# A mixture of experts: where TensorE reads the next tile's expert numbers

**Profiler page.** The page is one execution under the profiler, slowest core; times in us unless marked ns, Lnnn a source line. Parts: engine busy times, 40 slices in busy tenths (PEclk is TensorE's granted clock), DMA queues, the critical chain, the costliest instruction groups (busy, mean ns, idle before and its releaser), DMA issues. The chain is left out here.

```text
span 705.8 us, 22716 instructions
## 1 busy us (share of the span) xinstructions
PE 548.2 (78%) x8307; PEld 462.0 (65%) x8307; DVE 543.1 (77%) x1599; ACT 454.4 (64%) x1397; POOL 430.1 (61%) x852
## 2 busy tenths in 40 slices
PE   2788778989889879898798987986228887878882
PEld 1566566767677667676676766774228787878881
DVE  5689888888888987988878888786617677776772
ACT  3588586857767677686785867765216565666651
POOL 4061928777585675866757668547724656566663
PEclk9699899989989998998998999998559999999997
DMA  7988601110120110211112011011124444454420
GB/s 216 236 292 279 206 9 48 33 48 19 46 57 23 50 33 33 57 23 48 33 37 59 17 48 41 18 41 24 40 83 111 103 114 108 110 110 102 96 60 2
DMA packets 94286, 54.95 MB, mean 78 GB/s; under 512 B 48074, under 2 KB 90477, under 8 KB 94178
## 3 DMA queue, kind: packets, MB, share of 16 engines
q1 hardware_dynamic: 75882, 27.50, 17.3%
q0 software_dynamic: 5984, 13.13, 5.6%
q10 hardware_dynamic: 12312, 12.87, 5.5%
HBM read 17.78 MB, written 27.55 MB: 64 GB/s over the span
## 5 line engine op out<-in xcount | busy, mean ns | idle before, releaser
L765 ACT ACTIVATE pr<-bS,nmax 128x128 f32<-128x128 f32 x512 | 138.5, 379 | 59.9 <-DVE nmax L926 59.3
L685 POOL DMA_INDIRECT out<-ysum,rows x91 | 100.1, 1100 | 77.9 <-DVE ysum L1112 55.9
L926 DVE TENSOR_REDUCE nmax<-bS 128x4 f32<-128x512 f32 x128 | 81.9, 681 | 10.6 <-PE bS L1188 10.1
L1217 PE MATMUL bT<-ident,pr 128*128 128x128 f32 x512 | 75.8, 295 | 4.4 <-ACT pr L765 4.2
L672 POOL DMA_INDIRECT slots<-pay,slot x64 | 64.3, 1005 | 20.9 <-issue 19.7
L1099 DVE CAST staged<-staged 128x512 f16<-128x512 f32 x91 | 42.6, 468 | 43.6 <-ACT staged L843 39.5
L1217 PEld LDWEIGHTS bT<-ident,pr 128*128 128x128 f32 x512 | 64.4, 155 | 6.3 <-ACT pr L765 6.1
L1101 DVE TENSOR_TENSOR staged<-staged 128x512 f16<-128x512 f32 x91 | 63.0, 692 | 3.1
L843 ACT ACTIVATE staged<-bQ,bcols 128x128 f32<-128x128 f32 x124 | 35.3, 368 | 43.3 <-PE bQ L352 43.3
L627 POOL TENSOR_SCALAR ve<-mv 128x4 f32<-128x4 f32 x15 | 3.5, 233 | 75.9 <-DVE mv L967 75.8
L352 PE MATMUL bQ<-staged,experts 128*128 128x128 f16 x372 | 26.4, 222 | 28.0 <-issue 20.2
(11 more groups left out here) (272 smaller groups left out, 2077.7 us busy)
## 6 DMA issues: line engine op xcount, KB each, us to landing
slots<-blank ACTq DMA_DIRECT2D x5, 1496.0 KB, 6.9
rows<-slots SPq DMA_DIRECT2D x22, 264.0 KB
slots<-blank ACTq DMA_DIRECT2D x3, 1632.0 KB, 10.9
adj<-in_adj SPq DMA_DIRECT2D x32, 128.0 KB, 2.7
xs<-in_x SPq DMA_DIRECT2D x7, 512.0 KB, 7.5
staged<-slots SPq DMA_TRANSPOSE x91, 2.5
out<-ysum,rows POOLq DMA_INDIRECT x91, 2.5
staged<-in_L_ffn_W SPq DMA_DIRECT2D x1, 1024.0 KB
```

Source lines behind the costliest of these rows:

```text
L685: nc.gpsimd.indirect_dma_start(flat, bass.IndirectOffsetOnAxis(rows[i // SET % SETS][:, i % SET, D:D + 1].bitcast(U32), 0), ysum[k][:, :], ...
L765: last = nc.scalar.activation(pr[l][r][:, j, a, :], bS[j][:, a * T:(a + 1) * T], ACT.Exp, bias=nmax[l][r][:, j, a:a + 1])
L926: nc.vector.tensor_reduce(nmax[l][r][:, j, :], bS[j][:, :].rearrange("p (a k) -> p a k", k=T), axis=AX.X, op=ALU.max, negate=True).then_in ...
L1217: last = nc.tensor.transpose(bT[j][:, a * T:(a + 1) * T], pr[l][r][:, j, a, :], ident[:, :])
```

**Old kernel.**

| | before |
|---|---|
| time, median of 3 runs | 707.91 us (707.79 to 708.9) |
| time of the profiled execution | 707.56 us |
| its span in the profile | 705.8 us |
| TensorE matmul, busy | 548.2 us (78%) |
| TensorE weight load, busy | 462.0 us (65%) |
| VectorE, busy | 543.1 us (77%) |
| ScalarE, busy | 454.4 us (64%) |
| GpSimd, busy | 430.1 us (61%) |
| TensorE matmul, busy in 600 to 620 us | 16.62 of 20 us, granted clock 1.00 |

**Task.**

```python
gate_scores = x @ Wg + bg
_, idx = jax.lax.top_k(gate_scores, K)                      # K = 2 of E = 8
mask = jax.nn.one_hot(idx, E, dtype=x.dtype).sum(axis=-2)
...
h = jax.nn.gelu(jnp.einsum('td,edh->teh', xf, W1) + b1[None], approximate=False)   # D 128, H 256
y = jnp.einsum('teh,ehd->ted', h, W2) + b2[None]
out = jnp.einsum('ted,te->td', y, mf)
```

**Modification.** The reading of the numbers and the eight addresses of the first products become a function of their own. It is called for tile 0 ahead of the loop, and then for tile i + 1 between the first products of tile i and the second products of tile i - 2. Before, it stood at the head of `first`. The ten addresses of the second products stay at the head of `second`.

```diff
-                def first(i):
+                def address(i):
                     chosen[i] = numbers(ENGINE.PE, held, i)
                     for e in chosen[i]:
                         for k, c in W1:
                             pe.to_reg(e * EXPERT_BYTES + experts_at + k * 2 * HID + c * 2 * P + 2 * (P - 1))
+
+                def first(i):
                     pe.wait_ge(xr_in[i % LOADS], 16 * (i // LOADS + 1))
                     if i >= 3:
                         pe.wait_ge(H_gelu, i - 2)
...
+                address(0)
                 for i in range(TILES + BEHIND):
                     if i < TILES:
                         first(i)
+                    if i + 1 < TILES:
+                        address(i + 1)
                     if i >= BEHIND:
                         second(i - BEHIND)
```

**Outcome.** Change in run time: +0.52%.

The kernel became slower: 712.29 us after (median of 7 runs, 711.78 to 714.02), 709.69 us before (median of 7 runs, 707.79 to 710.71), ratio 1.0052 with a 95% interval of 1.0037 to 1.0067. The ratio on record is not simply that of the two medians, which differ by 2.60 us (1.0037). The profiled executions took 712.7 and 707.56 us, their spans 711.0 and 705.8 us.

What follows compares the result with a forecast made beforehand. The prediction took TensorE to set the pace in the stage of the experts, the reads' stops staying and the ten addresses adding 2 to 7 us. It gave no sum of its terms; it forecast 710.5 us, range 703.5 to 718.

Steps and rivals of the forecast that it cites:

- slower as the likeliest: Whole kernel: slower was given a chance of 0.48, faster 0.27, within 0.2% 0.25.
- TensorE itself sets the pace of the stage: Stage of the experts: TensorE has no gap between loads except the reads' stops, about 33 us over 23 reads.
- the read's stop would move along with the read and not vanish: Between first and second products: the stop, 1.43 us each, goes with the read, as VectorE's wait was hidden already.
- the ten addresses would cost 0.1 to 0.3 us per read: Behind the read, ahead of the second products: the ten addresses, hidden before, add 2 to 7 us over 23 reads.
- eighteen calculations in one place: In each tile, queued products must cover all eighteen; a few hundredths of a microsecond each would add some us.
- the stream may be further ahead after the first products: Behind the first products, which wait for nothing late, the instruction stream can be further ahead; no size given.
- The rival: If TensorE's queue is deep, each read starts 0.36 us earlier and 8 us go, to 700 us; faster 0.27.

Runs made afterwards that it cites:

- read_far: Kernel after the change, but the read takes tile i + 2's numbers and all eighteen addresses stand ahead of the first products: 701.61 us, ratio 0.9908.
- ten_early: Kernel after the change, but the ten addresses of the second products worked out ahead of the same pass's first products: 707.02 us, ratio 0.9978.
- read_only: Kernel after the change, but only the read moved, followed by the ten addresses; the eight return to the head of the first products: 707.78 us, ratio 0.9981.

**Why the prediction was right.**

The main cause of the loss: the change put the ten address calculations of the second products behind the read of the numbers, where no running product hides them. Each of the 22 stops of TensorE for such a read grew from 1.43 to 1.61 us on average, 3.99 us in all, and the stage of the experts grew by 3.89 us (167.09 to 170.98). Two runs show it from both sides. With the read moved as in the change but the ten addresses worked out ahead of the first products, the stop was 1.36 us and the kernel 0.9978 of the time before. With the read left in its old place and only the ten addresses put behind it, the stop was 1.66 us and the ratio 1.0052, the same as that of the change itself.

The prediction, 710.5 us from 707.91 us and slower as the likeliest, was right, step by step as follows. Its 2.6 us are also the difference of the measured medians, 709.69 and 712.29 us, but that is in part luck: it gave terms but no sum that comes to this figure, and the stage itself grew by 3.89 us.

- That TensorE itself sets the pace of the stage: right. The stage grew by 3.89 us where its stops grew by 3.99.
- That the read's stop would move along with the read and not vanish, as VectorE's low halves were there early and the read had no wait to hide in: right. The stops stayed, 21 of them between 540 and 690 us in both traces. The profile names VectorE's subtraction as the releaser of the stops after, but the subtraction that was needed had ended almost 2 us before, at 606.21 for a stop that ended at 608.16.
- That the ten addresses would cost 0.1 to 0.3 us per read, 2 to 7 us in all: right in mechanism and size. Alone they cost 1.66 - 1.43 = 0.23 us in the old place of the read and 1.61 - 1.36 = 0.25 us in the new one, 5.0 to 5.5 us over 22 stops. (The prediction counted 23 reads; that of tile 0 stands ahead of the stage's first product and makes no such stop.)
- That eighteen calculations in one place, in every tile, would add some microseconds where the queued products do not cover them: this did not happen. Between 535 and 690 us the timelines list no idle time before a weight load of either kernel but the stops at the reads.
- That the stream may be further ahead after the first products: right in direction, though no run shows how far ahead it is. Moving the read and its eight addresses, with the ten addresses out of the way ahead of the first products, took the stop from 1.43 to 1.36 us, 1.5 us in all. The rival, in which this was worth 0.36 us per read and the kernel would end at 700 us, was five times too large in that term.

The sum by the runs: -0.07 for the move and +0.25 for the ten addresses, +0.18 us per read, 22 times, about 4.0 us; the measured ratio of 1.0052 is 3.7 us.

So the cost of an address depends on its place. In the kernel after, all eighteen address calculations stand in front of the second products, and in the tiles without a read its timeline lists no idle time there between 535 and 690 us; behind a read the eighteen make the stop 1.61 us long, 0.25 us more than the eight alone (1.36). That queued products cover them in the other tiles is the author's estimate; no run shows the queue.

Not shown by a run is why the move alone gains. With the eight addresses behind the read, the stops ahead of the first products scatter from 1.34 to 1.64 us, while ahead of the second products 17 of 22 lie between 1.27 and 1.36 us. The trace of the kernel before points to VectorE, behind whose subtraction the read stands there, as one of its longer stops shows:

```profile
580.84 0.69 DVE L1101 TENSOR_TENSOR staged<-staged 128x512 f16<-128x512 f32 x1
...
581.91 0.71 PEld L1361 LDWEIGHTS bT<-experts,staged 128*128 128x128 f16 x12
...
584.09 0.69 PEld L352 LDWEIGHTS bO<-staged,experts 128*128 x12 [1.47 <-issue]
```

The subtraction ended at 580.84 + 0.69 = 581.53, 1.09 us before the weight loads stopped at 582.62. In 9 of the 22 stops it ended 1.04 to 1.09 us before, and these took 1.50 us on average; in the other 13 it ended at least 1.13 us before, and these took 1.38 us, close to the 1.36 of the moved read. From the end of the subtraction to the end of the stop both kinds took the same, 2.57 and 2.54 us. So the read in its old place seems to start only when the subtraction is done; no run took that wait away.

**What to carry to other kernels.**

In this kernel what stood in line behind a stop of TensorE's instruction stream added to the stop (ten addresses 0.23 to 0.25 us), even register arithmetic that made no idle time in the tiles without a read: when a read of run-time numbers is moved, look at what will stand between it and the next product, and put that arithmetic where products are running. Read the numbers a pass ahead of the arithmetic on them; here, with all eighteen addresses away from the read, 22 stops of 1.43 us became 21 of 1.15 us and the kernel took 0.9908 of the time before. And when the trace names a releaser for an idle stretch, count the tiles: if the instruction that the wait needs ended long before, the stop has another cause, such as instructions that the profile does not count as busy.

**What the runs showed of the hardware.**

With the register read of four tiles' numbers alone between two tiles' products, and those numbers first used a pass later, TensorE's weight loads still stopped for 0.99 to 1.29 us, 1.15 us on average over 21 stops (`read_far`); the expectation had given under 0.5 us for an instruction stream that goes on past a read until a number is used. With the eight addresses behind the read the stop was 1.36 us (`ten_early`), with the ten 1.37 us (`read_only`), with all eighteen 1.61 us (the change): 0.21 us for the eight, 0.22 us for the ten, and 0.24 to 0.25 us for either on top of the other. At an even price per calculation (1.61 - 1.15 = 0.46 us for eighteen) ten would have cost 0.05 us more than eight; no run shows why it was 0.01.
